# A register wait for the first down product, and moved steps on VectorE and GpSimd, in a fused attention and routed expert layer

## The edit

VectorE and GpSimd do the same work in another order, and one w1 chunk passes from GpSimd to VectorE (GpSimd splits chunks 0, 1 | 2, 3 | 8 in place of 0, 1, 2 | 3, 4 | 8). GpSimd's addition of the output bias for the last batch element goes from behind that element's first quad to behind its third. The first `down` waits, by a register, for the w2 chunks up to the four of its own expert, in place of all 16. In step 0 VectorE takes the low halves of tile 0's hidden values ahead of the w2 chunks, and those of tile 1 at the step's end. ScalarE and TensorE have one call each moved.

```diff
@@ -335,7 +335,7 @@
 
         FCH = E * DC * F // CH
         W1_ORDER = (0, 1, 2, 3, 4, 5, 8, 9, 10, 11, 12, 13, 6, 7, 14, 15)
-        W1_POOL = {1: (0, 1, 2), 2: (3, 4), 3: (8,)}
+        W1_POOL = {1: (0, 1), 2: (2, 3), 3: (8,)}
         W2_POOL = ()
 
         def plan_of(n):
@@ -591,7 +591,7 @@
                     rstd_step(mv3, var_e3, rstd3, var3_done, b, rstd3_done)
                 if gq == 3 and b >= 2 and not last:
                     send(b - 2)
-                if gq == 0 and last:
+                if gq == 2 and last:
                     add_b_out(b)
 
             def tile_x(n, par, n_half):
@@ -801,10 +801,10 @@
                     act.wait_ge(ht_done, 2 * n + c + 1)
                     a.activation(h1t_hi[:, par * F + c * CH:par * F + (c + 1) * CH], ht_ps[c][:, :],
                                  ACT.Relu).then_inc(h1t_hi_done, 1)
+                if n + 2 < NG:
+                    xg_evacuate(n + 2, par)
                 if n == 0:
                     w2_high(12, FCH)
-                if n + 2 < NG:
-                    xg_evacuate(n + 2, par)
 
             expert_tiles(step, act)
 
@@ -1146,7 +1146,7 @@
                 if gq == 1 and not first:
                     ffn_norm_a(b - 1, job(b, "out1"))
                 if gq == 1 and last:
-                    w1_low(5)
+                    w1_low(4, 5)
                 if gq == 2:
                     if not last:
                         x_low(b + 1, 1 - p)
@@ -1227,7 +1227,6 @@
             def late(n):
 
                 if n == 0:
-                    w2_low(10, FCH)
                     choose(side(B - 1, "lg"))
                 if n == 1:
                     dve.wait_ge(rk6_done, 1)
@@ -1256,16 +1255,21 @@
                         dve.wait_ge(plan_done[1], 1)
                     nxt = expert_of(n + 1)
                     h_bias(n + 1, 1 - par, nxt, 0)
+                if n != 1:
+                    ht_low(n, par, 0)
+                    ht_low(n, par, 1)
                 if n == 0:
                     w2_low(5, 7)
-                ht_low(n, par, 0)
-                ht_low(n, par, 1)
-                if n == 0:
-                    w2_low(7, 10)
+                    h_bias(n + 1, 1 - par, nxt, 1)
+                    w2_low(7, 8)
                 if two_ahead:
                     xg_low(n + 2, par)
-                if not last:
+                if 0 < n and not last:
                     h_bias(n + 1, 1 - par, nxt, 1)
+                if n == 0:
+                    w2_low(8, FCH)
+                    ht_low(1, 1, 0)
+                    ht_low(1, 1, 1)
                 late(n)
                 y_add(n, par, n_half)
 
@@ -1511,7 +1515,7 @@
 
             def down(n, par, ex):
                 if n == 0:
-                    pe.wait_ge(f2_lo_done, FCH)
+                    pe.wait_ge(f2_lo_done, ex * (FCH // E) + FCH // E)
 
                 for c in range(2):
                     pe.wait_ge(h1t_lo_done, 2 * n + c + 1)
@@ -1542,6 +1546,8 @@
                     expert["next"] = nxt = expert_of(n + 1)
                     up(n + 1, 1 - par, nxt, 0)
                 hidden_t(n, par)
+                if n == 1:
+                    up(n + 1, 1 - par, nxt, 1)
                 if n + 2 < NG:
                     x_in_tile(n + 2, par)
                 if n == 1:
@@ -1557,7 +1563,7 @@
                     pe.wait_ge(ysb_done, 3)
                     pe.wait_ge(m_free, job(B, "rk"))
                     rank(B - 1, bank_of(job(B, "rk"))).then_inc(m_done, 1)
-                if not last:
+                if n != 1 and not last:
                     up(n + 1, 1 - par, nxt, 1)
                 if n == 4:
                     pe.wait_ge(m_free, job(B, "rk") + 1)
```

## What the kernel has to compute

```python
# x: (8, 256, 256), ctx: (8, 256, 256); 16 heads of 64; 4 experts, F = 1024
def xattn(x, context, ...):
    xn = layernorm(x, gamma, beta)
    q, (k, v) = xn @ w_q, split(context @ w_kv)
    attn = softmax(einsum('bqhd,bkhd->bhqk', q * SCALE, k))
    out = einsum('bhqk,bkhd->bqhd', attn, v) @ w_out + b_out
    return out * tanh(gate)

def ffn(x, Wr, br, We1, be1, We2, be2):
    top = argmax(x @ Wr + br, axis=-1)                  # one expert for each token
    for e in range(4):
        h1 = relu(x @ We1[e] + be1[e])                  # "up"
        oe = h1 @ We2[e] + be2[e]                       # "down"
        out = out + (top == e) * oe
    return out

x = x + xattn(layernorm(x), ctx, ...)
x = x + ffn(layernorm(x), ...)
```

## Where the time went without the edit

| what | value |
|---|---|
| time, median of 3 runs (lowest to highest) | 556.33 us (555.67 to 558.19) |
| the profiled execution: its own time; its span | 555.05 us; 553.1 us |
| busy: TensorE, VectorE, ScalarE, GpSimd | 93%, 66%, 55%, 40% |
| chain that ended last: TensorE, VectorE, GpSimd, DMA | 82%, 8%, 3%, 3% |
| granted TensorE clock at 352 to 364, 364 to 376, 376 to 388 us | 1.00, 0.86, 1.00 |
| granted TensorE clock at 400 to 420, 420 to 440, 440 to 460 us | 0.87, 0.96, 1.00 |
| first down product (tile 0), 24 matmuls | 418.14 to 422.62 us |
| second down product (tile 1), 24 matmuls | 426.94 to 429.81 us |

### Profiler output for the unedited kernel

How to read it: one execution, slowest core, us unless ns; L and a number is a source line. 1 busy time by engine, 2 the same in 40 slices (tenths; PEclk the granted TensorE clock), 3 DMA queues, 4 the chain that set the end, 5 groups by cost and what they waited for, 6 DMA issues and landing times.

```text
span 553.1 us, 11752 instructions
## 1 busy us (share of the span) xinstructions
PE 516.2 (93%) x4202; PEld 454.5 (82%) x4202; DVE 365.6 (66%) x884; ACT 305.3 (55%) x868; POOL 221.4 (40%) x266
## 2 busy tenths in 40 slices
PE   2899999999999999999999999979967989999995
PEld 2678898888899889889888988867747879999994
DVE  3877657666765875675687577678696675555552
ACT  4777756666756667665676675749860101122220
POOL 1253453244453345435245534466412422222221
PEclk9999999999999999999999999989997999999999
DMA  8700052000000000000000000311900511111100
GB/s 264 239 23 1 0 219 107 1 21 1 2 20 20 2 20 21 1 1 21 20 2 20 1 2 12 107 67 59 341 21 9 174 50 39 40 39 40 32 30 8
DMA packets 20615, 29.02 MB, mean 52 GB/s; under 512 B 2383, under 2 KB 17104, under 8 KB 20432
## 3 DMA queue, kind: packets, MB, share of 16 engines
q1 hardware_dynamic: 17792, 19.86, 11.0%
q0 software_dynamic: 1680, 4.22, 2.0%
q10 hardware_dynamic: 1088, 4.19, 1.9%
HBM read 22.06 MB, written 6.60 MB: 52 GB/s over the span
## 4 chain that ended last, share of the span: by engine, by line
PE 82%; DVE 8%; DMA 3%; POOL 3%; issue 1%; ACT 1%; POOLq 0%; SPq 0%; DVEq 0%
PE bank L1283 17%; PE bank L1284 16%; PE bank L1285 16%; PE bank L1355 10%; PE bank L1342 9%; PE bank L1328 8%; PE bank L1509 2%; PE bank L1314 2%; DVE w_lo L1082 1%; POOL p_sb L563 1%; DMA w_lo<-in_w_kv 1%; POOL w_lo L572 1%; PE bank L1376 1%; DMA expert_rows<-stage,pos_i 1%; DMA out_x<-y_sb,idx 1%
## 5 line engine op out<-in xcount | busy, mean ns | idle before, releaser
L563 POOL TENSOR_TENSOR p_sb<-p_sb,inv_sum 128x512 f32<-128x512 f32 x128 | 132.7, 1051 | 150.6 <-DVE inv_sum L909 150.6
L683 ACT ACTIVATE p_sb<-bank,neg_max 128x256 f32<-128x256 f32 x256 | 118.8, 478 | 30.3 <-DVE neg_max L903 30.2
L691 ACT ACTIVATE pt_sb<-bank 128x512 f32<-128x512 f32 x128 | 70.3, 605 | 63.3 <-PE bank L1342 63.3
L903 DVE TENSOR_REDUCE neg_max<-bank 128x2 f32<-128x512 f32 x128 | 81.3, 678 | 8.1 <-PE bank L1328 8.1
L802 ACT ACTIVATE h1t_hi<-bank 128x512 fp32r<-128x512 f32 x38 | 20.7, 595 | 109.9 <-PE bank L1509 109.9
L898 DVE TENSOR_TENSOR qk_lo_sb<-bank,qk_hi_sb 128x512 fp32r<-128x512 f32 x64 | 44.0, 688 | 55.9 <-ACT qk_hi_sb L678 55.9
L1342 PE MATMUL bank<-ident,p_sb 128*128 128x128 f32 x512 | 68.0, 275 | 7.1 <-POOL p_sb L563 6.3
L1342 PEld LDWEIGHTS bank<-ident,p_sb 128*128 128x128 f32 x512 | 58.9, 143 | 10.7 <-POOL p_sb L563 8.6
L1355 PE MATMUL bank<-pt_sb,v_sb 128*64 128x256 f32 x512 | 62.3, 385 | 0.0
L683 ACT ACTIVATION_READ_ACCUMULATOR p_sb<-bank,neg_max 128x1 f32 x256 | 54.0, 211 | 0.0
L624 POOL DMA_INDIRECT out_x<-y_sb,idx x19 | 19.1, 1007 | 86.6 <-DVE y_sb L1197 86.3
(11 more groups left out here) (175 smaller groups left out, 1373.2 us busy)
## 6 DMA issues: line engine op xcount, KB each, us to landing
w_lo<-in_we ACTq DMA_DIRECT2D x4, 1024.0 KB, 8.9
w_lo<-in_we SPq DMA_DIRECT2D x4, 1024.0 KB, 9.8
xg<-expert_rows SPq DMA_DIRECT2D x19, 129.5 KB, 2.1
c_in<-in_ctx SPq DMA_DIRECT2D x8, 256.0 KB, 2.6
expert_rows<-xn SPq DMA_DIRECT2D x5, 388.5 KB, 3.8
x_all<-in_x SPq DMA_DIRECT2D x1, 1792.0 KB, 10.5
w_lo<-in_w_kv SPq DMA_DIRECT2D x3, 512.0 KB, 6.8
x_all<-in_be SPq DMA_DIRECT2D x1, 1536.0 KB, 7.5
```

Source lines behind the costliest of these rows:

```text
L563: g.tensor_tensor(pv, pv, rs, ALU.mult).then_inc(norm_done, 1)
L683: last = a.activation(p_sb[:, (h * TB + t) * S:(h * TB + t + 1) * S], s_ps[h][:, t * S:(t + 1) * S], ACT.Exp, bias=neg_max[:, h * TB + t:h ...
L691: a.activation(pt_sb[:, h * TB * S:(h + 1) * TB * S], t_ps[h % 2][:, :], ACT.Copy).then_inc(pt_done, 1)
L903: v.tensor_reduce(neg_max[:, h * TB:(h + 1) * TB], s_ps[h][:, :].rearrange("p (t k) -> p t k", t=TB), AX.X, ALU.max, negate=True).then_inc ...
```

## On the chip

New time over old: 0.9884, so faster.

| | before | after | ratio, 95% interval |
|---|---|---|---|
| first session, median (lowest to highest) | 556.19 us (555.67 to 558.19, 6 runs) | 550.18 us (547.73 to 553.64, 6 runs) | 0.9884 [0.9861, 0.9908] |
| second session, beside the experiments | 555.71 us (555.39 to 556.99, 7 runs) | 547.96 us (547.63 to 548.79, 4 runs) | 0.9854 [0.9837, 0.9870] |
| profiled execution: time; span | 555.05; 553.1 us | 548.55; 546.6 us | |
| mean granted clock, profiled execution | 0.989 | 0.995 | |

The change makes the kernel 6.0 us faster by the first session and 7.8 us by the second; both are clear of noise. The longer single runs of the first session after the change have the lower mean clock: 550.45 to 553.64 us at 0.986 to 0.988, against 547.73 to 549.92 us at 0.993 to 0.995.

The account below looks back on a forecast made before the run. The prediction took TensorE to set the end where the change acts, standing still in two places; 5 us (attention) + 3.3 us (down product) = 8.3 us, so 556.3 becomes 548.0 us, range 545.0 to 551.5 us.

Parts of the forecast that it names:

- Attention, forecast 5 us: Last quads of attention: 3.78 us wait for GpSimd's exponentials, 0.3 us second wait, 1 us for lower-clock matmuls: 5 us.
- GpSimd is ready before TensorE gets there: TensorE's 369.04 us wait: with the addition moved and two splits left, GpSimd is ready first, ending the 3.78 us wait.
- VectorE's extra split: The split passed from GpSimd to VectorE: about 0.6 us, should be hidden.
- First down product: At 418.14 us, waiting 7.56 us for w2 splits: would start at about 410.5 us, run about 2.9 us instead of 4.5.
- A new wait of some 4 us ahead of the second product: Second down product: splits still precede tile 1's low halves on VectorE, so TensorE waits again, some 4 us.
- the strongest way to no gain: GpSimd's normalisation late next quad, second down product inherits the whole wait at lower clock: about 555 us; no chance of its own.
- The worth of the down part: VectorE ahead of adding tile 0's result: can win its idle 3.94 us, counted as 3.3 us over next tiles' stores and loads.
- The later tiles should keep it: Later tiles, after both gains: bound by TensorE, so they should keep the gain of 8.3 us.

Follow-up runs that it names:

- the attention part: Kernel before with GpSimd's bias addition moved behind the third quad and one w1 chunk passed from GpSimd to VectorE: 551.81 us against 555.71, ratio 0.9928.

## Looking back

### Why the prediction was right, and which terms were mis-sized

The forecast was 548.0 us, 8.3 us less, from two gains: 5 us in the last quads of attention and 3.3 us around the first down product. Measured were 550.2 us (6.0 less) and, in a second session, 548.0 us (7.8 less). The cause is these two gains, each measured alone: the attention part took 3.9 us (551.8 against 555.7 us), the register wait by itself 4.7 us (551.0 against 555.7 us). Both together, with no other edit, gave 547.6 us against 555.6. That the second session's 548.0 us is the forecast to the tenth is luck in part: the terms missed in both directions. Read from the traces, attention gave 3.2 us in place of 5, the down product 4.0 in place of 3.3, and 0.8 us of the sum was lost on the later tiles, so 6.4 us in place of 8.3.

**Attention, forecast 5 us: mis-sized.** It was argued that GpSimd came late because its bias addition waited 4.46 us for a scatter, so that TensorE's transposes waited 3.78 us. That is so: moving the addition alone took 3.0 us off (552.5 against 555.6 us), and with the whole change the transposes' wait fell to 0.17 us. But the trace of the changed kernel shows only 3.2 us at the end of attention.

What the step "GpSimd is ready before TensorE gets there" passed over is what GpSimd's splits do to VectorE when they start 5.8 us earlier. They now lie beside a VectorE cast that GpSimd's splits did not touch before; it takes 2.87 us in place of 0.28, ends with GpSimd's second split (361.01 against 360.98 us), and delays the maxima that the exponentials need. Its recorded start (358.14 us) lies ahead of the first split's (358.47), at a time when GpSimd was still issuing the scatter. Later one w1 split on VectorE takes 1.77 us in place of 0.68 beside GpSimd's. With these two VectorE steps moved elsewhere the cast took 0.17 us and attention ended 5.5 us earlier than before the change, measured from the same point of the trace: about the forecast's size, without the loss of 2.2 us that it left out. Half of that loss belongs to the w1 split: with the attention edits alone it happened not to be held, and attention ended 1.1 us earlier than in the changed kernel. The Trainium skill, page "SBUF — State Buffer", section "Who interferes with whom", says that a VectorE cast in its two-port mode and GpSimd exclude each other, as do a VectorE instruction with two SBUF inputs and a GpSimd instruction that reads SBUF, one blocking fully until the other is done. The trace agrees that one blocks the other, and here the block outlasted one instruction: the cast was held through two splits in a row (2.51 us), and through three when there were three (4.11 us).

**VectorE's extra split, forecast as hidden: right, and passing it on gained more than it cost.** With the move of the bias addition alone, GpSimd keeping all its splits, attention ended 3.4 us earlier; with one split passed to VectorE as well, and nothing else, 4.3 us. VectorE's other w1 split beside GpSimd's took 0.68 us in both of these traces, so they compare like with like: 0.9 us, from two single executions, because the cast is held for one split less (2.87 us against 4.11). The changed kernel itself shows 3.2 us, as there that other split was held for 1.77 us.

**First down product, forecast to start with its low halves and to run in 2.9 us: right.** It ran from 407.07 to about 410.0 us with no wait, at the full clock. Taking its low halves first was not needed for the time: where VectorE's order stayed as before, the product waited 0.7 us for them, and the kernel took no longer.

**A new wait of some 4 us ahead of the second product, for tile 1's low halves behind the splits: right in size, not in what it was for.** It was 3.55 us, but tile 1's low halves were done at 415.9 us; TensorE stood until 417.45 us at the transposes that it has to do ahead of that product, for the fourth tile's normalised input, which VectorE makes behind its splits, these low halves and tile 0's result. The second product ran partly at the lower clock and took 4.4 us (2.9 before). This wait, with the lower clock behind it and GpSimd late in the next quad, was the strongest way to no gain in the forecast. In the next quad TensorE waited only 1.2 us for GpSimd (0.7 us before), and the wait ahead of the second product cost little, because VectorE reached the addition of tile 1's result only at 422.74 us, when the product had just ended, and without idle time.

**The worth of the down part, forecast 3.3 us from VectorE's idle 3.94 us: right in mechanism, a little low.** In the trace tile 1's result came 7.2 us earlier, of which 3.2 are attention, so 4.0. The forecast did not say which of the edits brings this: it is the register wait. It alone removed VectorE's idle time, and taking back every move inside the tile steps left the time as it was (547.6 us, 555.6 before the change beside it; with the moves 548.0 and 555.7 us).

**"The later tiles should keep it": nearly.** Of 7.2 us at tile 1, 6.4 were left at the end of the span. VectorE's timeline after the change shows two loads of tile rows that came late, at places where the kernel before has no such wait:

```profile
456.37 0.41 DVE L1095 TENSOR_SCALAR xfg<-xg 128x256 f32<-128x256 f32 x1 [1.22 <-DMA xg<-expert_rows]
...
470.24 0.41 DVE L1095 TENSOR_SCALAR xfg<-xg 128x256 f32<-128x256 f32 x1 [1.39 <-DMA xg<-expert_rows]
```

A second execution of the changed kernel had the same two waits (1.25 and 1.32 us). The kernel without the moves in the steps lost nothing on this way (6.9, then 7.2 us), and neither did the one with all the moves but the two VectorE steps placed elsewhere (9.4, then 9.4 us); so the loss belongs neither to the gain nor to the moves as such. What delays these loads is not shown.

### What to carry to other kernels

When one engine stalls, look at what its releaser waited for first: here one bias addition, itself waiting for a scatter, held GpSimd's whole queue, and moving that one call gave 3.0 us. The wait on the whole of a split weight cost here about what the engine that makes it stood idle afterwards, not what the waiting engine stood still (4.0 us were won, of VectorE's idle 3.9 us and TensorE's wait of 7.6 us). And before work is moved earlier on GpSimd, read which VectorE instructions lie in its new place: the gain here lost some 2.2 us to a cast of 0.3 us and a split of 0.7 us that were held.

### What the runs showed of the hardware

A VectorE cast that was held by GpSimd wasn't let in between GpSimd instructions that follow each other: it took 2.87 us beside two splits of 2.51 us, 4.11 us beside three of 3.75 us, and ended with the last of them each time (within 0.04 us). Of two splits side by side either can be held: a w1 split of VectorE that started 0.05 us after GpSimd's (383.65 and 383.60 us) took 1.77 us, and with the attention edits alone, where it started at 383.97 us, 0.06 us after GpSimd's, it took 0.68 us while GpSimd's took 1.88 in place of 1.28. So the recorded starts don't tell which of the two is held.

TensorE's first product behind a wait on a register's value followed the matmul ahead of it at the usual pace (407.07 after 406.85 us); the wait itself showed no cost.
